# Experts' results scattered to token order inside the expert stage, and added by plain accumulating transfers

## The edit

Each row that is scattered to xs_dram now carries a 129th word, its token's number, and the padding rows carry numbers of spare rows behind the 4096. In the expert stage GpSimd writes each result tile straight to its tokens' rows of a new DRAM buffer, moe_dram, by the numbers that came with the loaded tile. There are 8 buffers for loaded tiles instead of 4, and a buffer is loaded again only when the result of its tile has been written. In the next block GpSimd adds each batch onto res_all with one plain accumulating transfer of 256 KB instead of four indirect ones. Stage 1 gets seven small VectorE operations that make the numbers, ahead of the second normalisation.

```diff
--- before.py
+++ after.py
@@ -48,8 +48,10 @@
             return ctx.enter_context(nc.semaphore(name))
 
 
-        xs_dram = nc.dram_tensor("xs_dram", [SLOT_TILES * P, D], fp32, kind="Internal").ap()
-        ys_dram = nc.dram_tensor("ys_dram", [SLOT_TILES * P, D], fp32, kind="Internal").ap()
+        ROW = D + 1
+        SPARE = SLOT_TILES * P // 4
+        xs_dram = nc.dram_tensor("xs_dram", [SLOT_TILES * P, ROW], fp32, kind="Internal").ap()
+        moe_dram = nc.dram_tensor("moe_dram", [NT * P + SPARE, D], fp32, kind="Internal").ap()
         bt_dram = nc.dram_tensor("bt_dram", [NB, NS, L], fp32, kind="Internal").ap()
 
 
@@ -57,7 +59,8 @@
         res_all = sb("res_all", [P, NT, D])
         xnT_all = sb("xnT_all", [P, NB * L])
         nfT_all = sb("nfT_all", [P, NB * L])
-        nf_all = sb("nf_all", [P, NT, D])
+        nf_rows = sb("nf_rows", [P, NT, ROW])
+        nf_all = nf_rows[:, :, :].rearrange("p j e -> p (j e)")[:, 0:NT * D].rearrange("p (j d) -> p j d", d=D)
         vo_all = sb("vo_all", [P, NT, D])
         attn_all = sb("attn_all", [P, NT, D])
         const = sb("const", [P, t["const"].shape[1]])
@@ -148,7 +151,10 @@
             std = sb1("std", [P, 2, NT])
             eps = sb1("eps", [P, 1])
             z_w = sb1("z_w", [P, 2, TPB, D])
-            zeros = sb1("zeros", [P, SLOT_TILES * D // 4])
+            zeros = sb1("zeros", [P, SPARE // P, ROW])
+            pid = sb1("pid", [P, 1])
+            spare = sb1("spare", [P, SPARE // P])
+            token = sb1("token", [P, NT])
             bvb = sb1("bvb", [P, P])
             top = sb1("top", [P, NT])
             half = sb1("half", [P, NT])
@@ -175,6 +181,7 @@
             s_rs = sem("p1_rstd_ready")
             s_zero = sem("p1_zeros_ready")
             s_zd = sem("p1_slots_zeroed")
+            s_ids = sem("p1_row_numbers_ready")
             s_ones = sem("p1_bv_ones")
             s_bvb = sem("p1_bv_broadcast")
             s_wvo = sem("p1_wvo_ps")
@@ -209,17 +216,17 @@
                                  (gud[:, :, 2 * I + D:WE], t["down"][:, P:2 * P, :].rearrange("e p h -> p e h"))]:
                     sp.dma_start(dst, src).then_inc(s_we, 16)
 
-                sp.wait_ge(s_zero, 1)
+                sp.wait_ge(s_ids, 1)
                 z4 = xs_dram.rearrange("(a p r) d -> a p (r d)", a=4, p=P)
                 for a in range(4):
-                    sp.dma_start(z4[a], zeros[:, :]).then_inc(s_zd, 16)
+                    sp.dma_start(z4[a], zeros[:, :, :].rearrange("p r e -> p (r e)")).then_inc(s_zd, 16)
                 sp.wait_ge(s_zd, 64)
 
             @block.gpsimd
             def _(pool):
                 nc.gpsimd.memset(eps[:, :], LN_EPS).then_inc(s_eps, 1)
                 nc.gpsimd.memset(bvb[:, :], 1.0).then_inc(s_ones, 1)
-                nc.gpsimd.memset(zeros[:, :], 0.0).then_inc(s_zero, 1)
+                nc.gpsimd.memset(zeros[:, :, :], 0.0).then_inc(s_zero, 1)
                 nc.gpsimd.memset(W_dt[:, :], 0.0)
                 pool.wait_ge(s_ones, 1)
                 pool.wait_ge(s_w, 16 * 12)
@@ -318,7 +325,7 @@
                     act.wait_ge(S["score"], b + 1)
                     act.wait_ge(S["nf_ps"], b + 1)
                     for i in tiles(b):
-                        ins = nc.scalar.activation(nf_all[:, i, :], bank[bN[b % 2]][:, cols4(i)], ACT.Copy,
+                        ins = nc.scalar.activation(nf_rows[:, i, 0:D], bank[bN[b % 2]][:, cols4(i)], ACT.Copy,
                                                    scale=score[:, i:i + 1])
                     ins.then_inc(S["xs"], 1)
 
@@ -404,6 +411,14 @@
                 nc.vector.tensor_tensor(tmp[:, :], tmp[:, :], sumsq[:, :], ALU.mult).then_inc(s_var, 1)
                 dve.wait_ge(s_wvo, 1)
                 nc.vector.tensor_tensor(vobias[:, :], bank[bV][:, 0:D], rows[:, 0, :], ALU.add).then_inc(s_vob, 1)
+                link(nc.vector.tensor_reduce(pid[:, :], lower, X, ALU.add))
+                link(nc.vector.tensor_scalar(pid[:, :], pid[:, :], -1.0, float(P - 1), ALU.mult, ALU.add))
+                link(nc.vector.tensor_scalar(token[:, :], thr, pid[:, 0:1], None, ALU.add))
+                nc.vector.tensor_copy(nf_rows[:, :, D].bitcast(u32), token[:, :])
+                link(nc.vector.tensor_scalar(pid[:, :], pid[:, :], float(SPARE // P), float(NT * P), ALU.mult, ALU.add))
+                link(nc.vector.tensor_scalar(spare[:, :], slot_tile[:, 0:SPARE // P], pid[:, 0:1], None, ALU.add))
+                dve.wait_ge(s_zero, 1)
+                nc.vector.tensor_copy(zeros[:, :, D].bitcast(u32), spare[:, :]).then_inc(s_ids, 1)
                 dve.wait_ge(s_std, 2)
                 link(nc.vector.reciprocal(rstd12[:, :], std[:, 1, :]))
                 nc.vector.tensor_tensor(rstd12[:, :], rstd12[:, :], rstd1[:, :], ALU.mult).then_inc(s_rs, 1)
@@ -496,16 +511,17 @@
 
             UN = 4
             over = xnT_all[:, :]
-            xs_t = over[:, 0:UN * D].rearrange("p (u d) -> p u d", d=D)
+            XN = 8
+            yt = over[:, 0:UN * D].rearrange("p (u d) -> p u d", d=D)
             xT = over[:, 512:512 + 2 * P].rearrange("p (u s) -> p u s", s=P)
             th = over[:, 768:768 + 2 * I].rearrange("p (u i) -> p u i", i=I)
             ha = over[:, 1280:1280 + I]
             hm = over[:, 1536:1536 + 2 * I].rearrange("p (u i) -> p u i", i=I)
             hT = over[:, 2048:2048 + 2 * KI * P].rearrange("p (u k s) -> p u k s", k=KI, s=P)
-            yt = over[:, 2560:2560 + UN * D].rearrange("p (u d) -> p u d", d=D)
+            xs_t = over[:, 2560:2560 + XN * ROW].rearrange("p (u e) -> p u e", e=ROW)
             E = {n: sem("p4_" + n) for n in ("xT_ps", "xT", "gu_ps", "th", "ha", "hm", "hT_ps", "hT", "y_ps", "y")}
-            s_in = [sem(f"p4_slots_loaded_{i}") for i in range(UN)]
-            s_out = [sem(f"p4_slots_stored_{i}") for i in range(UN)]
+            s_in = [sem(f"p4_slots_loaded_{i}") for i in range(XN)]
+            s_out = [sem(f"p4_rows_sent_{i}") for i in range(UN)]
             taps_b = nfT_all[:, 0:TAPS * DI]
             gud_flat = gud[:, :, :].rearrange("p e w -> p (e w)")
 
@@ -530,7 +546,7 @@
 
                 sp.wait_ge(S["k_ps"], at(NB - 1, "k_ps", 1))
                 sp.wait_ge(s_sc, NT * 16)
-                for u in range(UN):
+                for u in range(XN):
                     sp.dma_start(xs_t[:, u, :], slots(xs_dram, u)).then_inc(s_in[u], 16)
                 sp.wait_ge(S["shg_ps"], at(NB - 1, "shg_ps", KI))
                 sp.dma_start(taps_b, t["conv_w"].rearrange("c k -> (c k)").rearrange("(a n) -> a n", a=1)
@@ -539,14 +555,10 @@
                                  (wi[:, 2 * HID:3 * HID].rearrange("p (k d) -> p k d", d=D),
                                   t["wd"].rearrange("(k p) d -> p k d", p=P))]:
                     sp.dma_start(dst, src).then_inc(s_lw, 16)
-                for u in range(SLOT_TILES):
-                    if u + UN < SLOT_TILES:
-                        sp.wait_ge(E["xT_ps"], u + 1)
-                        sp.dma_start(xs_t[:, u % UN, :], slots(xs_dram, u + UN)).then_inc(s_in[u % UN], 16)
-                    sp.wait_ge(E["y"], u + 1)
-                    sp.dma_start(slots(ys_dram, u), yt[:, u % UN, :]).then_inc(s_out[u % UN], 16)
-                for u in range(UN):
-                    sp.wait_ge(s_out[u], 16 * (SLOT_TILES // UN))
+                for u in range(SLOT_TILES - XN):
+                    sp.wait_ge(E["xT_ps"], u + 1)
+                    sp.wait_ge(s_out[u % UN], 16 * (u // UN + 1))
+                    sp.dma_start(xs_t[:, u % XN, :], slots(xs_dram, u + XN)).then_inc(s_in[u % XN], 16)
 
             @block.gpsimd
             def _(pool):
@@ -554,9 +566,16 @@
                     pool.sem_inc(S[n], per)
                 for i in range(NT):
                     pool.indirect_dma_start(xs_dram, bass.IndirectOffsetOnAxis(ap=pos[:, i:i + 1], axis=0),
-                                            nf_all[:, i, :], None).then_inc(s_sc, 16)
+                                            nf_rows[:, i, :], None).then_inc(s_sc, 16)
                     if i % TPB == TPB - 1:
                         pool.wait_ge(s_sc, (i + 1) * 16)
+                for u in range(SLOT_TILES):
+                    pool.wait_ge(E["y"], u + 1)
+                    pool.wait_ge(s_in[u % XN], 16 * (u // XN + 1))
+                    pool.indirect_dma_start(moe_dram, bass.IndirectOffsetOnAxis(ap=xs_t[:, u % XN, D:ROW].bitcast(u32), axis=0),
+                                            yt[:, u % UN, :], None).then_inc(s_out[u % UN], 16)
+                for u in range(UN):
+                    pool.wait_ge(s_out[u], 16 * (SLOT_TILES // UN))
 
             @block.tensor
             def _(pe):
@@ -647,12 +666,12 @@
                 round_(NB - 1, False)
 
                 def turn_x(u):
-                    pe.wait_ge(s_in[u % UN], 16 * (u // UN + 1))
+                    pe.wait_ge(s_in[u % XN], 16 * (u // XN + 1))
                     if u >= 2:
```

(13 more changed lines are left out.)

## The computation

```python
# s = attention(xn), xn = layernorm(x)
def _L0_ffn_ref(hidden_states, ...):
    normed = _layernorm(hidden_states, ln_w, ln_b)
    xf = normed.reshape(-1, h)
    logits = xf @ router_w
    top_idx = jnp.argmax(logits, axis=-1)
    top_score = jax.nn.sigmoid(jnp.max(logits, axis=-1))
    def body(acc, ew):
        g, u, d, e = ew
        w = jnp.where(top_idx == e, top_score, 0.0)[:, None]
        xe = xf * w
        hmid = jax.nn.silu(xe @ g) * (xe @ u)
        return (acc + hmid @ d, None)
    routed, _ = jax.lax.scan(body, jnp.zeros_like(xf), (gate_w, up_w, down_w, jnp.arange(E)))
    shared = jax.nn.silu(xf @ sh_gate) * (xf @ sh_up) @ sh_down
    return hidden_states + (routed + shared).reshape(b, s, h)
# x = x + s * silu(_L0_ffn_ref(xn, ...)), then layernorm
# layer 1: a convolution, a selective scan (16 states) and a gated feed-forward, x = x + s1 * g1
```

## The kernel as it stood

| what | us |
|---|---|
| time, median of 3 runs (range) | 857.69 (855.63 to 858.66) |
| the profiled execution: its own time, and the span of its trace | 858.88, 857.0 |
| busy, TensorE / VectorE / ScalarE / GpSimd | 674.9 / 674.2 / 485.3 / 516.6 |
| expert stage, from the first result tile's store to the last | 218.0 to 294.7 |
| a store of a result tile, issue to landing, median | 1.5 |
| gathers, first issue to last | 300.4 to 358.7 |
| first scan begins | 411.5 |
| a small VectorE operation of stage 1 (128 x 32) | 0.19 |
| granted TensorE clock, share of full: 150 to 270 us / 300 to 320 us / 320 to 360 us | 1.00 / 0.50 / 0.67 |

### Its profile

One profiled execution on the slowest core, in us unless ns is written; L12 is line 12 of the kernel. 1 busy time (PEld: TensorE's weight loads), 2 busy tenths in 40 slices (PEclk: granted clock), 3 DMA queues, 4 the chain that ended last, 5 costly groups with the idle time before them and its releaser, 6 DMA issues. The chain is left out here.

```text
span 857.0 us, 13505 instructions
## 1 busy us (share of the span) xinstructions
PE 674.9 (79%) x3984; PEld 499.7 (58%) x3984; DVE 674.2 (79%) x1174; ACT 485.3 (57%) x946; POOL 516.6 (60%) x281
## 2 busy tenths in 40 slices
PE   1948999998999614335889899898798897988573
PEld 1934656665555401213577787777677776778573
DVE  6855786876666434274999999989999999999994
ACT  1625666665434223151785875956858668586561
POOL 1006610000000088662489999999899999999993
PEclk9968999999999956675999999999999999999998
DMA  7501100001222123520211320413203213142000
GB/s 220 199 10 47 44 15 0 0 12 55 56 64 68 47 31 37 130 98 0 100 50 50 117 71 27 161 50 109 77 26 135 74 42 136 34 137 75 12 2 13
DMA packets 45062, 56.41 MB, mean 66 GB/s; under 512 B 6344, under 2 KB 35536, under 8 KB 45008
## 3 DMA queue, kind: packets, MB, share of 16 engines
q1 hardware_dynamic: 37648, 51.00, 18.3%
q0 software_dynamic: 5632, 4.20, 2.7%
q10 hardware_dynamic: 1728, 0.57, 0.3%
HBM read 46.06 MB, written 9.70 MB: 65 GB/s over the span
## 5 line engine op out<-in xcount | busy, mean ns | idle before, releaser
L1571 DVE TENSOR_TENSOR_SCAN xnT_all<-psum,nfT_all 128x1024 f32<-128x1024 f32 x128 | 285.3, 2269 | 2.7 <-issue 2.7
L1178 PEld LDWEIGHTS psum<-W_out,xnT_all 128*128 128x128 f32 x2048 | 242.4, 196 | 40.4 <-issue 38.5
L1178 PE MATMUL psum<-W_out,xnT_all 128*128 128x128 f32 x2048 | 244.9, 279 | 18.7 <-DVE acc L1587 18.7
L1323 ACT ACTIVATE psum<-delta,A 128x511 f32<-128x511 f32 x256 | 163.2, 678 | 40.1 <-DVE xnT_all L1571 39.3
L1076 POOL DMA_INDIRECT res_all<-ys_dram,pos x32 | 50.3, 1572 | 196.3 <-issue 196.3
L1158 POOL TENSOR_TENSOR nfT_all<-nf_all,du 128x1024 f32<-128x1024 f32 x64 | 149.1, 2357 | 24.1 <-DVE xnT_all L1571 22.9
L1158 POOL TENSOR_TENSOR nfT_all<-attn_all,du 128x1024 f32<-128x1024 f32 x64 | 149.6, 2360 | 4.0 <-DVE xnT_all L1571 4.0
L1587 DVE SCALAR_TENSOR_TENSOR acc<-psum,Cc,acc 128x128 f32<-128x128 f32 x352 | 96.5, 339 | 7.8 <-PE psum L1178 7.8
L1178 PE MATMUL psum<-vo_all,wgu 128*128 128x512 f32 (+1 forms) x96 | 51.2, 660 | 43.9 <-DVE hff L1607 43.7
L556 POOL DMA_INDIRECT xs_dram<-nf_all,pos x32 | 31.9, 996 | 68.3 <-issue 57.5
L1178 PE MATMUL psum<-vo_all,W_taps 128*128 (+4 forms) x128 | 59.9, 615 | 0.7 <-ACT vo_all L1341 0.7
(11 more groups left out here) (189 smaller groups left out, 1163.7 us busy)
## 6 DMA issues: line engine op xcount, KB each, us to landing
nf_all<-bt_dram SPq DMA_DIRECT2D x32, 512.0 KB, 5.3
attn_all<-bt_dram SPq DMA_DIRECT2D x32, 512.0 KB, 3.6
xs_dram<-zeros SPq DMA_DIRECT2D x4, 640.0 KB, 7.5
xnT_all<-xs_dram SPq DMA_DIRECT2D x40, 64.0 KB, 1.9
ys_dram<-xnT_all SPq DMA_DIRECT2D x40, 64.0 KB, 1.5
x_all<-in_x_dram SPq DMA_DIRECT2D x8, 256.0 KB, 6.2
out_dram<-ow SPq DMA_DIRECT2D x8, 256.0 KB, 2.4
gud<-in_gate_dram SPq DMA_DIRECT2D x1, 1024.0 KB, 6.7
```

Of the source, the lines that this page charges most:

```text
L1178: return nc.tensor.matmul(o, l, r, start=start, stop=stop)
L1323: ins = nc.scalar.activation(dA[:, i % RA, k, 1:L], delta[:, p, h, 1:L], ACT.Exp, scale=A[:, h, 2 * q + k:2 * q + k + 1])
L1571: nc.vector.tensor_tensor_scan(hring[:, i % R, :, :].rearrange("p n l -> p (n l)"), dA[:, i % RA, :, :].rearrange("p n l -> p (n l)"), dbx ...
```

## Timing with the edit

Run time went down by 2.6%.

The kernel after takes 834.31 us (median of 4 runs, 834.17 to 835.86) against 856.66 us of the kernel before on the same chip. The ratio is 0.9742, with a 95% interval of 0.9716 to 0.9769. The prediction was 834.5 us.

What follows compares the result with a forecast made beforehand. The prediction took GpSimd's gathers, for which ScalarE waits, to set the time between expert stage and first scan. 22 + 4 - 1.3 - 1.3, or 23 us less, gave 834.5 us, in a range of 826 to 847.

Steps and rivals of the forecast that it cites:

- The waits of ScalarE: Expert stage to first scan: without waits for gathers, the copy of the skip product stands at 337, 22 us earlier.
- The first batch: Next block, batch 0: one transfer lands in 4 to 6 us instead of four gathers, gaining 3 to 5 us.
- The guess of 2 us of GpSimd's time: Next block: GpSimd's time on one plain accumulating transfer, guessed at 2 us without a measured row.
- The bad case: Next block: an accumulating transfer costs GpSimd 6.2 us, batch 6 lands at about 346, only 11 us are left, 847.
- a scatter's later landing: End of the expert stage: the last scatter lands about 1.3 us later than a store, a loss of 1.3 us.
- The feared pace of 2.8 us a tile: Expert stage: scatters, loads and completions pace it at 2.8 us instead of 1.97, costing 33 us, 868; slower had 0.04.
- The seven small operations: Stage 1: seven added operations at 0.19 us each cost about 1.3 us.
- The main term: Next block's transfers: 22 us from the removed waits plus 4 us from batch 0's single transfer.

## Review

### Why the prediction was right

**The main cause.** The change gained 22 us because GpSimd now spends 1.3 us on the routed rows of a batch instead of 7.4, so ScalarE, which takes the batches in program order, stands still for none but the first. Before, it stood still six times, 43.3 us in all; after, once, for 17.6 us. The wait for batch 0, 14.7 us before and 17.6 after, holds the block's end both times. From GpSimd's first accumulating transfer to the copy of the skip product it took 58.5 us before and 33.4 after, which is 25.1 us. Putting 32 list-driven gathers back in place of the 8 plain transfers, with the scatter and all else kept, brought the stretch back to 58.6 us and made the kernel slower than before the change (863.3 us against 858.0). Leaving out three of every four gathers in the old kernel, and with them three quarters of the rows, took it to 826.5 us.

**The waits of ScalarE.** The prediction read from the chain of batch 0, the convolution, the product with W_x and the skip product that the copy could stand 22 us earlier. Measured from ScalarE's taking up of batch 0 it was 20.9 us. The mechanism and the size hold. The numbers to read were not GpSimd's 50 us of busy time but ScalarE's waits. The prediction named two of them, 14.7 us for batch 0 and 10.2 us for batch 6. There are four more: 0.2 us for batch 1 and these, for batches 2, 3 and 5 of the kernel before:

```profile
324.35 0.63 ACT L1331 ACTIVATE xnT_all<-res_all 128x512 f32<-128x512 f32 x1 [5.64 <-DMA res_all<-ys_dram,pos]
...
331.76 0.63 ACT L1331 ACTIVATE xnT_all<-res_all 128x512 f32<-128x512 f32 x1 [6.78 <-DMA res_all<-ys_dram,pos]
332.29 0.67 ACT L1347 ACTIVATE tconv<-psum,convb 128x512 f32<-128x512 f32 x1
...
347.14 0.63 ACT L1331 ACTIVATE xnT_all<-res_all 128x512 f32<-128x512 f32 x1 [5.85 <-DMA res_all<-ys_dram,pos]
```

ScalarE takes batches 0 to 3 ahead of the convolution's activation (`tconv`), 4 behind it, and 5 ahead of `ssm_out`, so the waits for batches 2 and 3 held back the convolution's result too. The five waits behind batch 0 came to 28.6 us, but only 20.9 us were gained, because ScalarE now waits for TensorE instead: 5.0 us for the convolution, 2.0 for the product with W_x and 2.0 for the skip product.

**The first batch.** The prediction put one transfer at 4 to 6 us to its landing, and 3 to 5 us of gain. ScalarE took the batch up 4.8 us behind the transfer's start, and the gain was 4.2. The guess of 2 us of GpSimd's time was high: it is 1.28 us. The bad case, that such a transfer costs GpSimd as much as four gathers, did not occur. The Trainium skill, on the page DMA: Bandwidth & Descriptors, Anatomy of one DMA — SWDGE (gpsimd) path, fits 2.0 us plus bytes over 436,000 for a transfer given out by GpSimd; that makes an estimate of 2.6 us for 256 KB. The trace shows a median of 4.4 us from issue to landing for these accumulating ones, and the measurement decides.

**The count of transfers is not the point.** A plain accumulating transfer for each tile, 32 in all, gave 834.0 us, the same as 8. GpSimd handed out one in 0.90 us on average, where a gather that reads a list of rows and adds took 1.84. A batch at 3.6 us keeps ahead of ScalarE; a batch at 7.4 does not.

**The step that was mis-sized: the block's end.** The prediction allowed 1.3 us for a scatter's later landing and nothing for GpSimd's drain, the instruction that ends its part of a block. The stretch from the last result tile to the next block's first VectorE operation grew by 6.9 us. The landing is the small part of it, 1.0 us: the last scatter had landed at 293.25, and GpSimd's drain ran from 293.54 for 5.93 us, while the other engines waited. Before, GpSimd had been idle since 117.7, its drain of 2.67 us long over, and SyncE's drain at the end took 0.01. With the scatter left out and SyncE storing the sorted tiles the stretch was 2.5 us again and the time 828.9 us. With two more drains at earlier places the last one took 0.70 us, and the time was 830.7 us. So the change left 3.6 us unclaimed that two earlier drains bring.

**What was not foreseen on the other side.** The expert stage became 2.7 us shorter, because TensorE no longer waited for loads of the next tile; the prediction took its pace as unchanged. Eight load buffers alone, in the old kernel, shortened it by 3.1 us and took the time to 853.5 us against 857.2 (ratio 0.9957, 0.994 to 0.9973). The feared pace of 2.8 us a tile did not come: 1.90 us, with scatters of 0.96.

**Stage 1.** The seven small operations held up the second normalisation by 1.2 us (20.17 against 18.96 us), as the 1.3 us foresaw. The stage still ended 1.5 us earlier, since the granted TensorE clock rose from 1.2 to 2.4 GHz at 25.5 us instead of 29.9. In all eight traced kernels stage 1 ended the later, the later the clock rose: at 60.76 us where it rose at 24.5, at 64.23 us where it rose at 31.3. That is no gain of the change: three traced kernels with the old code of stage 1 ended it at 61.33, 61.69 and 63.67 us.

**The copy of the skip product to the first scan.** These 3.1 us were not foreseen, and they go with the clock as well. TensorE ran the product with W_dt in 1.88 us at the full clock instead of 3.62 at the half. That gain came in each of the five traced kernels without the long queue of gathers; in the three with it the product took 3.3 to 3.6 us. The product with wd, later in this stretch, took 4.20 us instead of 5.49; before, the clock was at the half throughout it, and after, at the full until 377.1 us, in its first 1.5 us. This part is no gain of the plain transfers: with the slow gathers put back that product took 2.94 us, at the full clock, and the stretch was 49.68 us there, against 52.55 in the kernel before. Why the clock rises where it does stays open.

**The sum.** Foreseen were 22 + 4 - 1.3 - 1.3, or 23 us. By the two traces it was 20.9 + 4.2 for the transfers, 2.7 for the loads, 6.9 lost at the block's end, 1.5 + 3.1 that go with the clock, and 0.9 lost in small differences elsewhere: 24.6 us. Between the medians it was 22.35 us. The main term, 26 us foreseen and 25.1 measured, was understood. That the total came within a microsecond is luck: the drain that was missed and the gains that were missed, from the loads and the clock, nearly cancel.

### What to carry to other kernels

When an engine takes results in a fixed order and another hands them out one by one, compare the time per batch on both sides; once the producer is ahead, more speed or fewer transfers bring nothing, as 8 and 32 plain transfers show. Work moved to an engine that had been idle at a block's end can put that engine's own ending on the path. Look at the interval from the last work of the block to the first of the next, which no group of instructions shows. Where such an ending grows with the transfers given out, an earlier drain, in time that the engine has to spare, takes it off the path.

### What the runs showed of the hardware

- GpSimd's drain, counted behind its last work, took 0.07 us with no transfers since the last drain, 0.70 us with 8 scatters, 0.75 us with 8 plain accumulating transfers of 256 KB, 2.67 to 2.83 us with 32 scatters, 2.70 us with 32 gathers and 5.93 us with 72 scatters. In these traces that is 0.08 to 0.09 us for each transfer, of whatever kind or size. All of the 72 had landed before the drain of 5.93 us began.
- An indirect scatter of 128 rows of 512 bytes took 0.96 us of GpSimd; an indirect accumulating gather of as many rows took 1.54 us, with 0.30 us between two; 32 plain accumulating transfers of 64 KB took 28.8 us, which is 0.90 us each with no gap. One of 256 KB took 1.28 us.
- A list of rows that are neighbours in DRAM is no cheaper for GpSimd than a scattered one: 1.542 us a gather when the rows lay in token order, 1.542 us when they lay by expert.
